# Bias rows written by ScalarE in place of TensorE bias products, and a new step order, in a one-core language-model tower

## The edit

ScalarE copies the bias, now loaded as a full 128x512 tile, into banks 3, 4 and 6 (`seed_wo`, `seed_ff`), and the bias matmuls and the preparation of their rows are gone; the products that follow add to the bank. GpSimd writes the token numbers into the records ahead of `scatter`, in place of after the slots. The order inside `step` is changed on ScalarE, VectorE and TensorE. At the start, the first matmuls of TensorE read a zeroed `lq[0]` in place of `bo_rows`.

```diff
-        bo_rows, b2_rows = (sb(name, [P, 512], F32R) for name in ("bo_rows", "b2_rows"))
+        bo_all, b2_all = (sb(name, [P, 512]) for name in ("bo_all", "b2_all"))
...
-            wo_ps=2, t2=4, h2=4, y=4, score=4, one_plus=1, base=4,
+            wo_seed=2, wo_ps=2, ff_seed=1, t2=4, h2=4, y=4, score=4, one_plus=1, base=4,
...
-            for dst, src in ((bv_raw, "b_v"), (bo_raw, "b_o"), (b2_raw, "b_2")):
-                sp.dma_start(dst, a[src]).then_inc(s_const, 16)
+            sp.dma_start(bv_raw, a["b_v"]).then_inc(s_const, 16)
+            for dst, src in ((bo_all, "b_o"), (b2_all, "b_2")):
+                sp.dma_start(dst[:, :], a[src][0, :].partition_broadcast(P)).then_inc(s_const, 16)
             sp.dma_start(raw_v, a["w_v"]).then_inc(s_stage["v"], 16)
...
+            def put_token(b):
+                scattered(pool, b - 1)
+                done(pool.tensor_copy(rec[:, :, TOKEN].bitcast(I32), token_rows[:, bass.ds(b * TILES, TILES)]), "token")
+
             def scatter(b):
-                after(pool, "base", b)
-                after(pool, "slot", b)
-                after(pool, "weight", b)
-                done(pool.tensor_copy(rec[:, :, TOKEN].bitcast(I32), token_rows[:, bass.ds(b * TILES, TILES)]), "token")
-                after_apart(pool, ("token", b, 0))
+                after_apart(pool, ("token", b, 0), ("weight", b, 0), ("base", b, TILES - 1), ("slot", b, 0))
...
+                if not first:
+                    put_token(b - 1)
                 add_ln2b(b)
...
-            def take_kv(b):
-                after(sc, "kv_ps", b)
-                after(sc, "out_ps", b - 1)
-                done(sc.activation(kv[0][:, :], ps[:, 3, :], ACT.Copy), "kv_hi")
+            def take_kv(b, i):
+                if i == 0:
+                    after(sc, "kv_ps", b)
+                    after(sc, "out_ps", b - 1)
+                    done(sc.activation(kv[0][:, :], ps[:, 3, :], ACT.Copy), "kv_hi")
+                    return
                 after(sc, "kv_hi", b, 0)
                 done(sc.activation(kv[1][QK:P, :], f32(kv[0][0:QK, :]), ACT.Copy), "kv_hi")
+
+            def seed_wo(b, p):
+                if p == 0:
+                    after(sc, "kv_lo", b)
+                else:
+                    after(sc, "prod", b)
+                done(sc.activation(ps[:, 3 + p, :], bo_all[:, :], ACT.Copy), "wo_seed")
+
+            def seed_ff(b):
+                after(sc, "final", b - 1)
+                done(sc.activation(ps[:, 6, :], b2_all[:, :], ACT.Copy), "ff_seed")
 
             def router_tanh(b):
 
@@ -647,9 +660,11 @@
             def step(b, first=False, second=False, last=False):
                 more = not last
                 take_qk(b)
+                take_v(b, (0,))
                 scale_heads(b, 0)
-                take_v(b, (0, 1))
-                v_hi(b, (0, 1))
+                take_v(b, (1,))
+                v_hi(b, (0,))
+                v_hi(b, (1,))
                 if not first:
                     make_y(b - 1, 0)
...
-                v_hi(b, (2, 3))
+                take_v(b, (2,))
+                take_v(b, (3,))
+                if not first:
+                    router_tanh(b - 1)
+                v_hi(b, (2,))
+                v_hi(b, (3,))
...
                 lq_hi(b)
+                take_lk(b)
                 take_gate(b, 1)
-                take_lk(b)
-                if not first:
-                    router_tanh(b - 1)
+                if not first:
                     make_base(b - 1)
                 if more:
                     rows_hi(b + 1, 0)
@@ -674,47 +692,51 @@
                 take_gate(b, 3)
                 if more:
                     rows_hi(b + 1, 1)
-                take_kv(b)
-                gated_hi(b, 0)
+                take_kv(b, 0)
+                if not first:
+                    seed_ff(b - 1)
+                take_kv(b, 1)
                 if more:
                     take_h(b + 1, 0)
                     rows_hi(b + 1, 2)
+                seed_wo(b, 0)
+                gated_hi(b, 0)
+                if not first:
+                    switch_table(ACT.Gelu_apprx_tanh)
                 gated_hi(b, 1)
-                if not first:
-                    switch_table(ACT.Gelu_apprx_tanh)
                 if more:
                     rows_hi(b + 1, 3)
                 gated_hi(b, 2)
+                if not first:
+                    take_ys(b - 1)
                 if more:
-                    if not first:
-                        take_ys(b - 1)
                     take_h(b + 1, 1)
-                    gated_hi(b, 3)
+                gated_hi(b, 3)
                 if last:
-                    take_ys(b - 1)
-                    gated_hi(b, 3)
+                    seed_wo(b, 1)
                     for g in range(FC // 2):
                         gelu(b - 1, g)
                         hid_hi(b - 1, g)
                     return
+                if not first:
+                    gelu(b - 1, 0)
...
+                make_z(b + 1, 0)
+                if not first:
                     gelu(b - 1, 1)
-                make_z(b + 1, 0)
+                seed_wo(b, 1)
+                zT_hi(b + 1, 0)
+                make_z(b + 1, 1)
                 if not first:
                     hid_hi(b - 1, 1)
-                zT_hi(b + 1, 0)
-                if not first:
                     gelu(b - 1, 2)
+                zT_hi(b + 1, 1)
+                if not first:
                     hid_hi(b - 1, 2)
-                make_z(b + 1, 1)
-                zT_hi(b + 1, 1)
...
-            ve.memset(f32(bo_rows[:, :]), 0.0).then_inc(s_set, 1)
+            ve.memset(f32(lq[0][:, :]), 0.0).then_inc(s_set, 1)
...
-            def tail2(b, p, pairs=1):
+            def tail2_x(b, p):
                 after(ve, "rstd1", b)
                 after(ve, "h_plus", b)
-                for t in range(2 * p, 2 * p + 2 * pairs):
-                    done(ve.scalar_tensor_tensor(x2[:, t, :], ps[:, 3 + t // 2, half(t)], mv[1][:, t, 0:1], ln2w_all,
+                for t in (2 * p, 2 * p + 1):
+                    done(ve.scalar_tensor_tensor(x2[:, t, :], ps[:, 3 + p, half(t)], mv[1][:, t, 0:1], ln2w_all,
                                                  ALU.subtract, ALU.mult), "t2")
-                for t in range(2 * p, 2 * p + 2 * pairs):
+
+            def tail2_h(b, p):
+                for t in (2 * p, 2 * p + 1):
                     after(ve, "t2", b, t)
                     done(ve.scalar_tensor_tensor(x2[:, t, :], x2[:, t, :], rstd[1][:, t:t + 1], h_plus[:, t, :],
                                                  ALU.mult, ALU.add), "h2")
-                for q in range(p, p + pairs):
-                    after(ve, "h2", b, 2 * q + 1)
-                    normal_stats(2, b, q, lambda t: x2[:, t, :])
-                    if q == 1:
-                        root_arg(2, b, 1.0, EPS)
-
-            def scores(b, p):
+
+            def tail2_stats(b, p):
+                after(ve, "h2", b, 2 * p + 1)
+                normal_stats(2, b, p, lambda t: x2[:, t, :])
+                if p == 1:
+                    root_arg(2, b, 1.0, EPS)
+
+            def tail2(b, p):
...
-                    scores(b - 1, 0)
+                    scores(b - 1, (0,))
                 split_v(b, (1,))
                 if not first:
-                    scores(b - 1, 1)
+                    scores(b - 1, (1,))
                 if not first and not second:
                     result(b - 2)
+                if not first:
+                    scores(b - 1, (2,))
+                    scores(b - 1, (3,))
                 rope(b, 1)
                 if first:
                     for c in range(DC):
                         split_half_lo("w1", c, both(w_1, lambda x: x[:, c:c + 1, :]), raw_1[c])
                 split_v(b, (2,))
-                if not first:
+                split_v(b, (3,))
+                if not first:
...
+                    make_weight(b - 1)
                     count_higher(b - 1, (0,))
-                split_v(b, (3,))
-                if not first:
-                    count_higher(b - 1, (1, 2, 3))
-                    make_weight(b - 1)
+                    count_higher(b - 1, (1,))
+                    count_higher(b - 1, (2,))
+                    count_higher(b - 1, (3,))
+                take_lk(b)
+                if not first:
                     make_slot(b - 1)
-                take_lk(b)
-                take_quad(b)
-                split_lq(b)
                 if more:
                     rows_lo(b + 1, 0)
-                mask_quad(b)
+                split_lq(b)
+                take_quad(b)
                 if more:
                     rows_lo(b + 1, 1)
+                mask_quad(b)
                 split_kv(b)
                 gate_out(b, 0)
+                if more:
+                    h_stats(b + 1, 0)
                 gate_out(b, 1)
                 split_gated(b, 0)
                 if more:
                     rows_lo(b + 1, 2)
```

(134 more changed lines are left out.)

## What the kernel has to compute

```python
h = adaptive_embedding(x)                      # gathered rows @ projections, (16, 512, 256)
x1 = ln(ln_plain(h)) * ln1_w + ln1_b
qk = silu(x1 @ Wqk.T + bqk); v = silu(x1 @ Wv.T + bv); gate = silu(x1 @ Wg.T + bg)
quad_q, lin_q, quad_k, lin_k = rope(qk * gamma + beta)
attn = relu(quad_q @ quad_k.T / 64 + pos_bias) ** 2      # inside groups of 64 tokens
quad_out = attn @ v
lin_out = lin_q @ (lin_k.T @ v / n)
out = (gate * (quad_out + lin_out)) @ Wo.T + bo          # bo: the projection bias
h = h + ln(out) * ln2_w + ln2_b
y = ln_plain(h)
top_scores, top_idx = top_k(y @ w_router, 256)           # half of the 512 tokens
sel = y[top_idx]
update = sigmoid(top_scores) * (gelu(sel @ W1 + b1) @ W2 + b2)   # b2: the second FFN bias
out = h + y.at[top_idx].add(update)
```

## The kernel as it stood

| | before |
|---|---|
| median of 3 runs | 836.88 us (836.15 to 838.11) |
| the profiled execution, its own time | 838.47 us |
| its span | 836.7 us |
| PE busy | 783.0 us (94%) |
| DVE busy | 605.3 us (72%) |
| ACT busy | 581.4 us (69%) |
| POOL busy | 298.3 us (36%) |
| mean granted TensorE clock | 0.977 |

### One profiled run, no edit

One profiled execution on the slowest core, in us unless ns is written; L12 is line 12 of the kernel. 1 busy time (PEld: TensorE's weight loads), 2 busy tenths in 40 slices (PEclk: granted clock), 3 DMA queues, 4 the chain that ended last, 5 costly groups with the idle time before them and its releaser, 6 DMA issues. The chain is left out here.

```text
span 836.7 us, 16471 instructions
## 1 busy us (share of the span) xinstructions
PE 783.0 (94%) x5261; PEld 699.5 (84%) x5261; DVE 605.3 (72%) x1563; ACT 581.4 (69%) x1080; POOL 298.3 (36%) x335
## 2 busy tenths in 40 slices
PE   8697899999999999999999999999999999999765
PEld 6487798988989898898989898898889889897655
DVE  4776769687776869687676968777685978767371
ACT  3745768686876869686776868687686967677242
POOL 3213425243342515243341524334251533434012
PEclk9889999999999999999999999999999999999888
DMA  5311212212130211213120221212021121313012
GB/s 180 130 51 28 82 28 72 76 46 101 33 113 14 88 45 46 101 33 113 33 88 25 75 71 46 101 33 101 22 85 50 46 101 33 113 26 97 25 39 89
DMA packets 25581, 56.07 MB, mean 67 GB/s; under 512 B 3861, under 2 KB 12629, under 8 KB 25560
## 3 DMA queue, kind: packets, MB, share of 16 engines
q0 software_dynamic: 9920, 32.88, 13.0%
q1 hardware_dynamic: 15640, 22.93, 8.6%
HBM read 26.34 MB, written 29.46 MB: 67 GB/s over the span
## 5 line engine op out<-in xcount | busy, mean ns | idle before, releaser
L405 POOL TENSOR_TENSOR rstd<-arg,neg_half 128x4 f32<-128x4 f32 x48 | 64.6, 1345 | 300.4 <-DVE arg L798 300.4
L586 ACT ACTIVATE act<-ps,early 128x256 f32<-128x256 f32 x128 | 53.5, 469 | 57.6 <-PE ps L281 52.5
L279 PE MATMUL ps<-ys_hi,w_hi 128*128 128x256 f32 x256 | 76.2, 298 | 10.2 <-DVE ys_lo L836 10.2
L787 DVE BATCH_NORM_STATS2 stats<-ps 128x6 f32<-128x256 f32 x64 | 24.4, 423 | 79.5 <-PE ps L281 79.5
L888 DVE TENSOR_TENSOR gate<-ps,gate 128x512 f32<-128x512 f32 x64 | 44.3, 691 | 47.7 <-PE ps L1255 47.3
L428 POOL DMA_INDIRECT by_rank<-rec,slot x64 | 65.9, 1029 | 28.9 <-issue 16.4
L1214 PE MATMUL ps<-w_hi,hid_hi 128*128 128x256 f32 x256 | 72.6, 283 | 3.6 <-DVE hid_lo L841 3.6
L396 POOL DMA_INDIRECT rows<-in_table,ids_now x68 | 67.2, 988 | 19.1 <-issue 18.3
L280 PE MATMUL ps<-w_o_hi,v_or_gated_lo 128*128 128x256 f32 x256 | 73.6, 288 | 0.0
L279 PE MATMUL ps<-w_o_hi,v_or_gated_hi 128*128 128x256 f32 x256 | 73.6, 287 | 0.0
L609 ACT ACTIVATE v_or_gated_hi<-gate 128x512 fp32r<-128x512 f32 x64 | 40.0, 625 | 48.2 <-DVE gate L888 48.2
(11 more groups left out here) (181 smaller groups left out, 2649.8 us busy)
## 6 DMA issues: line engine op xcount, KB each, us to landing
sel<-by_rank SPq DMA_DIRECT2D x16, 514.0 KB, 3.7
out<-rec SPq DMA_DIRECT2D x16, 512.0 KB, 2.9
rec<-in_w_w SPq DMA_DIRECT2D x4, 512.0 KB, 6.9
rows<-in_table,ids_now POOLq DMA_INDIRECT x68, 3.8
by_rank<-rec,slot POOLq DMA_INDIRECT x64
late<-in_late SPq DMA_DIRECT2D x1, 640.0 KB
v<-in_w_v SPq DMA_DIRECT2D x1, 512.0 KB, 3.4
v<-in_w_g SPq DMA_DIRECT2D x1, 512.0 KB, 4.5
```

The costliest lines, as they stand in the source:

```text
L279: eng.matmul(o, lhs[0], rhs[0], start=start, stop=False, skip_group_check=shared)
L405: done(pool.tensor_tensor(rstd[i][:, :], arg[i][:, :], neg_half[:, :], ALU.pow), f"rstd{i}")
L586: done(sc.activation(act[:, g % 2, TOP * (f % 2):TOP * (f % 2) + TOP], ps[:, 5 + 2 * (g % 2), half(f)], ACT.Gelu_apprx_tanh, bias=b_1[:, f ...
```

## Forecast, written ahead of the run

The prediction took TensorE to bound the kernel where the change acts. It summed 836.9 - 19.2 (bias matmuls) - 3 + 2 (order) + 1.5 (start) to about 818 us, range 811 to 827.

## Measured

New time over old: 0.9755, so faster.

| | before | after |
|---|---|---|
| median of 4 runs each | 837.5 us (836.15 to 841.61) | 818.31 us (814.54 to 819.42) |
| ratio after to before | | 0.9755, 95% interval 0.973 to 0.978 |
| span of the profiled execution | 836.7 us | 816.8 us |
| PE busy | 783.0 us | 768.8 us |
| ACT busy | 581.4 us | 609.6 us |

A forecast was written before the change was run, and what follows sets the result against it.

The forecast's parts named there:

- the bias term: Projection and second FFN banks: taking out three bias matmuls a batch saves 1.2 us each batch, 19.2 us in all.
- the order term: Step order: 3 us gained of the idle time before the first FFN product, 2 us lost between attention outputs.
- TensorE bounds the kernel in mid-run: Mid-run: 47.2 us of matmuls in 48 us, so removing a matmul shortens the batch unless a new wait appears.
- ScalarE's copies, 1.9 us a batch, stay off the path: Each batch: three ScalarE copies of 0.62 us, about 1.9 us, placed well before TensorE needs the bank.
- The broadcast biases cost 1.5 us at the start: Kernel start: 0.5 MB of broadcast biases load ahead of weights, for perhaps 1.5 us more.
- Strongest rival: Between attention outputs: TensorE waits over 1.6 us more in each of 15 batches, about 842 us; slower given 0.06.

## Afterwards

### Why the prediction was right, and where it was not

The measured 19.2 us have two causes, and each was run alone. Taking 48 bias matmuls out of a TensorE stream that is nearly gap-free gives 11.2 us (825.9 us against 837.1 with the biases left out and nothing in their place). The new way of writing the bias takes back 3.3 of them (829.2 us with ScalarE's copies in the old order): 2.3 us lie at the start, where weights queue behind the broadcast loads, and the rest was not isolated. The new order gives another 11.2 us (825.9 us with the bias matmuls kept), and it comes from two short waits of TensorE: the two moves that end them give 12.8 us by themselves (824.3 us). That the predicted 818 us met 818.3 was luck: the bias term was 8 us too large and the order term about 10 too small, and the two errors cancelled.

- *TensorE bounds the kernel in mid-run, so a matmul less shortens the batch.* Right. With the bias matmuls gone a batch fell from 47.74 to 46.96 us.
- *Three bias matmuls cost 1.2 us a batch, 19.2 in all.* This term was mis-sized. It multiplied the mean duration in the table of groups, 0.40 us, but matmuls overlap, and the next start came 0.22 to 0.23 us later. The 48 cost 11.2 us. The warning was in the same table: 256 matmuls of 0.298 us in one group show 76.2 us, yet in the timeline they start 0.12 us apart. The page "Perfetto Trace Analysis" of the Trainium skill ("Identifying the Most-Contended Engine") says that matmul busy share is not a good measure of how close a kernel is to roofline, "because pipelined PE instructions look smaller in the trace". This trace agrees that the durations mislead, but they look larger: 0.39 us of duration for 0.22 us of stream.
- *ScalarE's copies, 1.9 us a batch, stay off the path.* Right. Batches with them and with nothing in their place are 46.97 and 46.96 us long.
- *The new order is worth about 1 us (3 gained before the FFN product, 2 lost between attention outputs).* Wrong in size and in place. Nothing was gained before the FFN product: the transposes of the selected rows start 2.11 us ahead of it before and after, with ScalarE's copy of 0.60 and VectorE's subtraction of 0.69 in between, and the idle time ahead of it is 10.1 us in place of 10.2. The step assumed that VectorE comes late there because of other work; in mid-run it was waiting for ScalarE's copy. Nothing was lost between attention outputs: after, each follows the last by 0.81 us from its eight small matmuls. What was gained lies elsewhere. The score transposes now come one gate product earlier, so VectorE's rank counts, and the low part of the linear keys behind them, are done before the key-value product needs it: 0.4 us a batch, 829.5 us with that move alone against 837.6. The third embedding product no longer waits for its low part between two outputs: 0.5 us a batch, 831.6 us with that move alone. The table of waits did not show these at their size (0.3 us in all at the key-value product, 4.3 at the embedding products), since TensorE's idle time begins only when the modelled end of the last matmul has passed: the key-value product starts 0.53 us after the start of the matmul ahead of it, 0.30 more than undisturbed, but only 0.13 us after its end.
- *The broadcast biases cost 1.5 us at the start.* The mechanism was right and the size a little low. The start is 2.0 us longer after (32.7 against 30.7 us to the first qk activation), and in the old order it is 2.3 longer with the copies than with nothing in their place. The weights of v and g, queued behind 0.5 MB of broadcasts, landed 5.7 and 6.5 us after issue in place of 3.4 and 4.5, and TensorE waited 1.8 us for the latter.
- *Strongest rival: TensorE waits 1.6 us more a batch with less padding between outputs, about 842 us.* It fell: 818.3 us, and in mid-run no wait between the outputs in the trace of after.

Left open: the part behind the last qk activation is 1.9 us shorter after. It lay between 85.7 and 88.3 us in the profiled executions of all kernels, at different clocks, and no run isolated a cause. The token numbers were not moved by themselves; they are among the rest of the new order, with which a batch is 0.2 us longer than with the two moves alone (47.04 against 46.84).

### What to carry to other kernels

Price a matmul in a busy stream by the distance between two starts in the timeline, not by the duration or the busy sum of its group. Look for waits of such an engine by the same distances, against an undisturbed neighbour of the same shape: the table of waits showed 0.3 us in the whole run where 0.4 us in every batch was lost. And when an engine waits for something short, look at what stands ahead of it on the other engine and what starts that; moving the score transposes forward gave 0.4 us a batch, about as much as removing two of the bias matmuls (2 x 0.23 us).

### What was not expected of the hardware

The first whole batch differs by 3 us between executions at work that is the same on TensorE, with the granted clock. Busy time by stretch (start:end us, length; busy us and count of PE, PEld, DVE, ACT and POOL; granted clock; DMA share, GB/s), before, then with the score transposes moved forward alone:

```profile
30.66:78.86 48.20, 40.69 (x221) 34.78 (x221) 32.55 (x63) 27.77 (x48) 6.17 (x6) 0.87 0.07 22
```

```profile
30.93:76.03 45.10, 37.70 (x221) 32.15 (x221) 32.58 (x63) 27.78 (x47) 6.19 (x6) 0.93 0.07 24
```

Both have 221 matmuls and, ahead of the stretch, 22.95 and 23.15 us of TensorE busy in 30.7 and 30.9 us at a granted clock of 0.93. In the stretch the clock, whose two levels are 1.2 and 2.4 GHz, is on average 0.87 of full speed before and 0.93 with the moved transposes, and TensorE is busy 3.0 us longer for the same matmuls. What made the clock differ stays open. The 3 us are more than the 2.1 us between the kernels with one move each (829.5 and 831.6), so spans of single executions cannot rank them. The distance of batches at clock 1.00 can: with the moved transposes nine of them in a row lie between 47.33 and 47.43 us.
